# A two-layer graph and expert kernel: the joint between attention and the first expert reordered

**Profile.** One profiled execution on the slowest core, in us unless ns is written; L12 is line 12 of the kernel. 1 busy time (PEld: TensorE's weight loads), 2 busy tenths in 40 slices (PEclk: granted clock), 3 DMA queues, 4 the chain that ended last, 5 costly groups with the idle time before them and its releaser, 6 DMA issues.

```text
span 946.2 us, 15022 instructions
## 1 busy us (share of the span) xinstructions
PE 936.6 (99%) x5315; PEld 841.1 (89%) x5315; DVE 702.7 (74%) x1320; ACT 501.4 (53%) x841; POOL 8.5 (1%) x28
## 2 busy tenths in 40 slices
PE   9999999999999999999999999999999999999998
PEld 8899888888888888888888888888888888888886
DVE  8998877777677866777677867776777767786774
ACT  7774655555545545555555455454555554555542
POOL 1000100000000000000000000000000000000000
PEclk9999999999999999999999999999999999999999
DMA  6200272222222222222222222232222222222201
GB/s 169 59 1 1 68 176 80 76 69 90 90 89 68 70 85 89 89 72 79 71 89 89 88 67 67 88 89 89 70 78 74 89 89 85 70 67 89 89 23 55
DMA packets 54386, 74.06 MB, mean 78 GB/s; under 512 B 2816, under 2 KB 35712, under 8 KB 54233
## 3 DMA queue, kind: packets, MB, share of 16 engines
q1 hardware_dynamic: 54308, 73.65, 25.4%
q10 hardware_dynamic: 50, 0.05, 0.0%
HBM read 72.41 MB, written 1.28 MB: 78 GB/s over the span
## 4 chain that ended last, share of the span: by engine, by line
PE 94%; DVE 4%; ACT 1%; issue 1%; DMA 0%; SPq 0%; DVEq 0%
PE y_ps L1090 16%; PE y_ps L1091 16%; PE y_ps L1092 16%; PE r_ps L1090 14%; PE r_ps L1091 14%; PE r_ps L1092 14%; PE y_ps L1107 3%; DVE oh_src L691 1%; PE y_ps L1201 1%; DVE oh_dst L695 1%; PE r_ps L1101 0%; DVE stats L777 0%; DVE acc L992 0%; DVE ex_lin L833 0%; DVE wg_lo L742 0%
## 5 line engine op out<-in xcount | busy, mean ns | idle before, releaser
L1090 PE MATMUL y_ps<-w_hi,h_hi 128*125 128x512 f32 x640 | 252.8, 395 | 0.0
L1091 PE MATMUL y_ps<-w_lo,h_hi 128*125 128x512 f32 x640 | 251.8, 393 | 0.0
L1092 PE MATMUL y_ps<-w_hi,h_lo 128*125 128x512 f32 x640 | 251.2, 392 | 0.0
L945 DVE TENSOR_TENSOR h_lo<-g,h_hi 128x314 fp32r<-128x314 f32 (+1 forms) x192 | 114.2, 595 | 143.2 <-ACT h_hi L539 143.2
L1092 PEld LDWEIGHTS y_ps<-w_hi,h_lo 128*125 128x125 f32 x640 | 118.5, 185 | 30.2
L1090 PEld LDWEIGHTS y_ps<-w_hi,h_hi 128*125 128x125 f32 x640 | 118.9, 186 | 9.4 <-ACT g L584 0.2
L1091 PEld LDWEIGHTS y_ps<-w_lo,h_hi 128*125 128x125 f32 x640 | 118.9, 186 | 8.9
L1090 PE MATMUL r_ps<-s_hi,wt_hi 128*128 128x314 f32 x372 | 114.5, 308 | 0.0
L1091 PE MATMUL r_ps<-s_lo,wt_hi 128*128 128x314 f32 x372 | 114.4, 307 | 0.0
L1092 PE MATMUL r_ps<-s_hi,wt_lo 128*128 128x314 f32 x372 | 114.1, 307 | 0.0
L572 ACT ACTIVATE wt_hi<-t_raw 128x1024 fp32r<-128x1024 f32 x62 | 65.8, 1061 | 87.8 <-DVE t_raw L968 87.7
(11 more groups left out here) (177 smaller groups left out, 1584.4 us busy)
## 6 DMA issues: line engine op xcount, KB each, us to landing
w_raw<-in_w SPq DMA_DIRECT2D x128, 512.0 KB, 3.5
b_all<-in_b SPq DMA_DIRECT2D x1, 1920.0 KB
acc<-in_x SPq DMA_DIRECT2D x1, 1200.0 KB
out_x<-acc SPq DMA_DIRECT2D x5, 240.0 KB
xt_raw<-in_w_gnn SPq DMA_DIRECT2D x1, 1024.0 KB, 11.8
xn<-in_a_vec SPq DMA_DIRECT2D x2, 240.0 KB
xn<-in_b_w SPq DMA_DIRECT2D x1, 240.0 KB
b_all<-in_b SPq DMA_DIRECT2D x1, 80.0 KB
```

Of the source, the lines that this page charges most:

```text
L945: dve.tensor_tensor(h_lo[q % 2][:, tile, cols], g[:, tile, cols], h_hi[q % 2][:, tile, cols].bitcast(F32), ALU.subtract).then_inc(h_ready, 1)
L1090: pe.matmul(out_ap, lhs[0], rhs[0], start=start, stop=False, skip_group_check=onto)
L1091: pe.matmul(out_ap, lhs[0], rhs[1], start=False, stop=False, skip_group_check=onto)
L1092: return pe.matmul(out_ap, lhs[1], rhs[0], start=False, stop=stop, skip_group_check=onto)
```

**Timings so far.**

| | before |
|---|---|
| time, median of 3 runs | 948.14 us (947.98 to 948.48) |
| profiled execution, its time | 947.96 us |
| profiled execution, its span | 946.2 us |
| granted TensorE clock, mean of the span | 1.000 |
| TensorE busy | 936.6 us, 99% |
| VectorE busy | 702.7 us, 74% |
| ScalarE busy | 501.4 us, 53% |
| TensorE busy within 70 to 80 / 90 to 100 / 100 to 110 us | 9.26 / 9.61 / 8.61 us |
| TensorE busy within 110 to 200 us | 90.00 us |

**Computes.**

```python
edge_index = jnp.stack([src, dst])                    # 10,000 edges, 625 nodes, width 512
x = x + gnn(layernorm(x), edge_index, W, b_w, a, b_a)
x = x + ffn(layernorm(x)[None], rw, rb, w1, b1, w2, b2)[0]

# gnn
h = nodes @ W + b_w
e = leaky_relu((h @ a[:512])[dst] + (h @ a[512:])[src] + b_a)
w = exp(e)
denom = segment_sum(w, dst)
out = segment_sum((w / denom[dst])[:, None] * h[src], dst)

# ffn: soft tree of depth 3 over 8 experts, hidden width 2048
for d in range(3):
    p = sigmoid(x @ rw[off:off + n].T + rb[off:off + n])
    leaf = (leaf[:, :, None] * stack([1.0 - p, p], axis=2)).reshape(n_tok, 2 * n)
h = gelu(einsum("nd,edh->neh", x, w1) + b1)
y = einsum("neh,ehd->ned", h, w2) + b2
out = einsum("ned,ne->nd", y, leaf)
```

**Patch.**

- Counts: in the last two steps, block 2 moves from the group whose chunks are split (step 18 first, step 19 last) into the group that runs both steps in the middle. ScalarE makes `attn_hi` of block 0 before it takes block 2's counts.
- VectorE makes two weight pieces (`front_lo(2, 3)`) before the last counts, not after the transpositions.
- The transposition of block 2 (NB + 2) stands ahead of the last fifth of block 4's attention; ScalarE normalizes block 1 before it copies block 0 to `xt_raw`; VectorE makes `xt_lo` of block 0 after, not before, block 3's layernorm.
- The first classic product (u = 0) runs its eight matmuls on `xt_hi`, then the transposition of block 3, then its four matmuls on `xt_lo`; before, it began when `xt_lo` of block 2 was there.
- The classic products come in the order 0, 2, 4, 1, 3, 5, 6, 7, and u = 3, 4, 5, 6, 7 write other banks; outputs of the first slice stand between 5, 6 and 7.
- Token sums are split in other places: 0 and 1 before the tree's Exp, 2 and 3 behind the second classic step; the leaf probabilities, the output weights' rest and two token sums' rests come later on VectorE.

The diff, cut to its core:

```diff
@@ -267,7 +267,9 @@
         FRONT_LO = [wb_lo[s][:, 2 * t:2 * t + 2, :, :] for s in range(2) for t in range(2)] + [w2_lo[0][:, t, :] for t in range(2)]
 
         TRANSPOSED = [r_ps[:, bank, :] for bank in (0, 1, 2, 0, 1, 1, 0, 2, 1)] + [y_ps[:, 3, :]]
-        CLASSIC_OUT = [r_ps[:, 0, :], r_ps[:, 1, :], r_ps[:, 2, :], y_ps[:, 4, :], y_ps[:, 3, :]] + [r_ps[:, b, :] for b in range(3)]
+        CLASSIC_OUT = [r_ps[:, 0, :], r_ps[:, 1, :], r_ps[:, 2, :], y_ps[:, 3, :], y_ps[:, 2, :], y_ps[:, 4, :],
+                       r_ps[:, 0, :], r_ps[:, 1, :]]
+        CLASSIC_ORDER = (0, 2, 4, 1, 3, 5, 6, 7)
         AGG = ((y_ps[0:TB, 0, 0:DA], r_ps[0:TB, 1, 0:DB]), (y_ps[0:TB, 1, 0:DA], r_ps[0:TB, 0, 0:DB]),
                (y_ps[0:TB, 2, 0:DA], r_ps[0:TB, 2, 0:DB]), (y_ps[0:TB, 3, 0:DA], y_ps[0:TB, 4, 0:DB]),
                (y_ps[0:TB, 0, 0:DA], y_ps[0:TB, 1, 0:DB]))
@@ -495,13 +497,17 @@
             exponentials(3)
             take_counts(2, 1)
             exponentials(4)
+            attention_hi(0)
             take_counts(2, 2)
-            attention_hi(0)
             take_counts(2, 3)
...
 
+            def token_sum_hi(i):
+                act.wait_ge(s_ready, i + 1)
+                act.activation(s_hi[:, i, :, :], s_raw[:, i, :, :], ACT.Copy).then_inc(s_hi_ready, 1)
+
             def take_logits(hf):
                 act.wait_ge(router_done, hf + 1)
                 n0, w = HALVES[hf][0], min(HALVES[hf][1], N - HALVES[hf][0])
@@ -513,8 +519,8 @@
 
             second_normalize(0)
             transposed_hi(NB)
+            second_normalize(1)
             transposed_raw(NB)
-            second_normalize(1)
             transposed_hi(NB + 1)
             second_normalize(2)
             transposed_raw(NB + 1)
@@ -527,9 +533,11 @@
             transposed_hi(NB + 4)
             transposed_raw(NB + 3, NB + 4)
             take_logits(1)
+            token_sum_hi(0)
+            token_sum_hi(1)
 
             act.wait_ge(tree_done, 1)
-            act.activation(e_neg[:], y_ps[0:TB, 2, 0:8 * NB].rearrange("p (b n) -> p b n", b=NB), ACT.Exp,
+            act.activation(e_neg[:], y_ps[0:TB, 4, 0:8 * NB].rearrange("p (b n) -> p b n", b=NB), ACT.Exp,
                            scale=-1.0).then_inc(e_neg_ready, 1)
 
             def hidden_hi(e, q, part):
@@ -551,7 +559,7 @@
 
                 pair = e * (3 * QP) + 3 * q
                 if classic:
-                    act.wait_ge(classic_done, 4 * q + 4)
+                    act.wait_ge(classic_done, CLASSIC_ORDER.index(4 * q + 3) + 1)
                     act.activation(g[:, 1, HW:NT], CLASSIC_OUT[4 * q + 3][:, 0:HW], ACT.Gelu,
                                    bias=b1_now[:, 2 * q + 1:2 * q + 2]).then_inc(gelu_done, 1)
                 else:
@@ -578,21 +586,16 @@
 
             def classic_step(q):
                 for hf in range(2):
-                    act.wait_ge(classic_done, (1, 3, 5, 6)[2 * q + hf])
+                    act.wait_ge(classic_done, CLASSIC_ORDER.index(4 * q + hf) + 1)
                     if q >= 1:
...
                     hidden_hi(0, q, hf)
-                if q == 0:
-                    for i in range(3):
-                        act.wait_ge(s_ready, i + 1)
-                        act.activation(s_hi[:, i, :, :], s_raw[:, i, :, :], ACT.Copy).then_inc(s_hi_ready, 1)
-                else:
-                    output_weights_hi(0, q)
-                    act.wait_ge(classic_done, 4)
+                if q == 1:
+                    act.wait_ge(classic_done, CLASSIC_ORDER.index(3) + 1)
                     weights_hi(0, 2)
-                act.wait_ge(classic_done, 4 * q + 3)
+                act.wait_ge(classic_done, CLASSIC_ORDER.index(4 * q + 2) + 1)
                 if q >= 1:
                     act.wait_ge(h_ready, 3 * q)
                 act.activation(g[:, 1, 0:HW], CLASSIC_OUT[4 * q + 2][:, 0:HW], ACT.Gelu,
@@ -640,9 +643,10 @@
             act.wait_ge(b1_ready, 1)
             classic_step(0)
             tile_b(0, 0, classic=True)
-            act.wait_ge(s_ready, 4)
-            act.activation(s_hi[:, 3, :, :], s_raw[:, 3, :, :], ACT.Copy).then_inc(s_hi_ready, 1)
             classic_step(1)
+            token_sum_hi(2)
+            output_weights_hi(0, 1)
+            token_sum_hi(3)
             for q in range(CLASSIC, QP):
                 step(0, q)
             with act.Fori(1, E - 1) as e:
@@ -843,6 +847,7 @@
                 add_lower(2, jb)
                 add_upper(2, jb)
 
+            front_lo(2, 3)
             last_counts(0)
             weights(0)
             last_counts(1)
@@ -889,9 +894,9 @@
             denominators(1, 3)
             second_layernorm(1)
             second_layernorm(2)
-            transposed_lo(NB, from_raw=True)
             denominators(3, 4)
             second_layernorm(3)
+            transposed_lo(NB, from_raw=True)
             transposed_lo(NB + 1, from_raw=True)
             transposed_lo(NB + 2)
             denominators(4, 5)
@@ -1054,24 +1059,24 @@
                 dve.wait_ge(p_done[3], done)
                 dve.tensor_tensor(z_b[:, 0:HW], u2[:], r_ps[:, 1, 0:HW], ALU.add).then_inc(c12_ready, 1)
 
-            front_lo(2, 3)
             token_sums()
             front_lo(4, 5)
+            token_sum_lo(0)
+            token_sum_lo(1)
             hidden_lo(0, 0, 0)
             hidden_lo(0, 0, 1)
-            leaf_probabilities()
-            for i in range(3):
-                token_sum_lo(i)
             hidden_lo(0, 0, 2)
-            token_sum_lo(3)
             weight_differences(0, 2)
...
             hidden_lo(0, 1, 1)
-            output_weights_lo(0, 1)
             for part in range(3):
                 weights_lo_part(0, 2, part)
+            token_sum_lo(2)
+            output_weights_lo(0, 1)
+            token_sum_lo(3)
+            leaf_probabilities()
             for q in range(CLASSIC, QP):
                 step(0, q)
             with dve.Fori(1, E - 1) as e:
@@ -1180,7 +1185,7 @@
             count_steps(14, gr=2, first=True)
             for i in range(15, 18):
                 count_steps(i, gr=2)
-            for part, blocks in (((18,), (2, 3, 4)), ((18, 19), (0, 1)), ((19,), (2, 3, 4))):
+            for part, blocks in (((18,), (3, 4)), ((18, 19), (0, 1, 2)), ((19,), (3, 4))):
                 pe.wait_ge(oh_ready, (part[-1] + 1) * STEP)
                 pe.wait_ge(oh_far_ready, sum(ACT_ROWS[:part[-1] + 1]))
                 for jb in blocks:
@@ -1231,9 +1236,10 @@
             for jb in range(NB):
                 if jb == 2:
                     transpose_block(NB + 1)
+                if jb == 4:
+                    transpose_block(NB + 2)
                 m = attend(4, jb, (0, 1))
             m.then_inc(agg_done, 1)
-            transpose_block(NB + 2)
 
             def router(hf):
 
@@ -1254,29 +1260,50 @@
                 pe.wait_ge(ffn_vec_in, 48)
                 pe.wait_ge(logits_ready, 2)
                 for b in range(NB):
-                    m = pe.matmul(y_ps[0:TB, 2, 8 * b:8 * b + 8], logits[:, b * TB:(b + 1) * TB], select[:],
+                    m = pe.matmul(y_ps[0:TB, 4, 8 * b:8 * b + 8], logits[:, b * TB:(b + 1) * TB], select[:],
                                   start=True, stop=True)
                 m.then_inc(tree_done, 1)
 
-            def classic(q, tile, halves=(0, 1), between=None):
-
-                if tile == 0 and 0 in halves:
-                    pe.wait_ge(front_ready, 2 * q + 2)
-                for hf in halves:
-                    u = 4 * q + 2 * tile + hf
-                    if 1 <= u <= 2 or u == 4:
-                        pe.wait_ge(xt_raw_ready, (4, 3, 0, NB)[u - 1])
-                    elif u == 7:
-                        pe.wait_ge(half_gelu_done, 1)
-                    elif u >= 5:
-                        pe.wait_ge(gelu_done, u - 4)
-                    for k in range(DK):
-                        cols = slice(hf * HW, (hf + 1) * HW)
-                        w = (wb_hi[q][:, 2 * tile + k // 2, k % 2, :], wb_lo[q][:, 2 * tile + k // 2, k % 2, :])
-                        m = product(CLASSIC_OUT[u][:, 0:HW], w, (xt_hi[:, k, cols], xt_lo[:, k, cols]), k == 0, k == DK - 1)
-                        if k == 1 and between is not None:
-                            between()
-                    m.then_inc(classic_done, 1)
+            def classic(u, between=None):
+
+                q, tile, hf = u // 4, u // 2 % 2, u % 2
+                cols = slice(hf * HW, (hf + 1) * HW)
+                pe.wait_ge(front_ready, 2 * q + tile + 1)
+                if u == 1:
+                    pe.wait_ge(xt_raw_ready, 4)
+                elif u == 2:
+                    pe.wait_ge(xt_raw_ready, 3)
+                elif u == 3:
+                    pe.wait_ge(xt_raw_ready, NB)
+                elif u == 4:
+                    pe.wait_ge(y_added, 3)
+                elif u == 5:
+                    pe.wait_ge(e_neg_ready, 1)
+                elif u >= 6:
+                    pe.wait_ge(gelu_done, u - 5)
```

(64 more changed lines are left out.)

**After the run.** Run time stayed within half a per cent, down by 0.21%.

| | before | after |
|---|---|---|
| time, median of 14 runs each | 948.09 us (947.95 to 948.48) | 946.05 us (945.77 to 946.26) |
| ratio after to before | | 0.9979, 95% interval 0.9972 to 0.9986 |
| profiled execution: time, span | 947.96, 946.2 us | 946.26, 944.5 us |
| TensorE busy | 936.6 us | 937.8 us |

The account below looks back on a forecast made before the run. TensorE was taken to bound the kernel, busy 99% of the span and without a gap from 110 us on. The terms 1.9 + 0.15 - 0.15 gave about 1.9 us, so 946.2 us, range 945.5 to 947.3.

Parts of the forecast that it names:

- The term that was sized too high: At the joint of attention and first product: the product starts at about 99.8 instead of 101.69 us, winning 1.9 us.
- The subtraction that was not needed: At the router behind the first product: its wait for block 4's sum, near 102.1 us, may give back 0.1 to 0.2 us.
- The 0.74 us wait ahead of the attention: TensorE's wait for `attn_hi`: gives only about 0.15 us, as block 0's counts wait for the last one-hot, ending at 74.52 us.
- The new order of products: Behind the joint: the order only needs to keep TensorE fed; no gain of its own was counted.
- The way to slower: VectorE's late rests end 4 us after the first Strassen step wants them: 1.9 us lost, about 950.2 us; slower: 0.05.

**Why the prediction was right.**

**The main cause.** The first expert product starts 1.65 us earlier (100.04 instead of 101.69 us), because the chain that leads to it became shorter: block 2's transposition stands ahead of the last fifth of the attention and no longer behind it, block 1's normalization no longer waits for a copy on ScalarE, and the product begins on `xt_hi` and no longer waits for `xt_lo`. From block 0's transposition to the product it was 7.09 us and is 5.41. TensorE shows no gap from there to its last matmul, which starts 1.78 us earlier (939.71 instead of 941.49 us), so the start passes through to the end. With these three put back together, and all the rest of the change left in, the stretch was 7.08 us again and the kernel took 947.84 us, 1.79 us more than the changed one's 946.05, of a gain of 2.04.

**Shares of it.** Put back alone, the product that waits for `xt_lo` cost 0.81 us, the transposition behind the last fifth of attention 0.59 us, and the normalization of block 1 behind a copy 0.54 us. Their sum, 1.94, is close to the 1.79 of all three together: they are links of one chain between TensorE and ScalarE, each with hardly any slack.

**The term that was sized too high.** The prediction gave the start of the product 1.9 us, as it would come at 99.8 us, when `xt_hi` would be ready and the attention at its end. Measured from block 0's transposition it was 1.68 us, 0.2 us less. The attention was near its end as forecast (its next matmul was due near 99.83 us, by the starts of those before). What failed is the hand-over from `xt_hi`: ScalarE began it at 99.31 us and ended it at 99.90, not 99.8, and the product started 0.14 us behind that end. This wait of about 0.2 us is not shown as idle, but the distance from the start of `xt_hi` to the product is 0.73 us here and 0.74 us in the run where the wait is shown (block 2's transposition put back behind the attention).

**The subtraction that was not needed.** The prediction took 0.1 to 0.2 us off because the router's first half might wait for block 4's sum. The sum ended at 101.98 us and the router began at 102.30, with no wait: this step failed. A further 0.13 us were won behind the start, which the prediction did not have (from the first product to the first Strassen sum it was 29.05 us before, 130.74 - 101.69, and 28.92 after, 128.96 - 100.04). With the early start's three parts put back it was 28.92 us as well (130.78 - 101.86), so these 0.13 us belong to the moves behind the joint; which of them was not isolated. The main term was too high, the subtraction needless and the 0.13 us missing (1.68 for the joint, 0.12 for the counts and 0.13 behind make 1.93 of the 2.04 us); that these errors cancel, so that the time came within 0.2 us of the forecast, is luck.

**The 0.74 us wait ahead of the attention.** The prediction said that it would give about 0.15 us, since the last one-hot (made at 74.6 us) holds the counts, and VectorE paces the attention behind them. With the counts' order put back alone the wait returned at 0.74 us and the time was 946.24 us, 0.19 more, where the single runs of the two kernels overlap. Most of that wait had just changed place: TensorE now waits 0.19 us for the one-hot, and its counts end at 79.23 us (74.69 + 4.54) instead of 78.70 (before, the last run of counts began at 65.00 and took 13.70 us). The two profiles laid side by side would have shown no gain at all there (block 0's counts are taken at 76.03 and 76.02 us), since this execution began the counts' last run 0.13 us later. Measured from that beginning it is 10.90 against 11.02 us, a gain of 0.12 us, near the forecast.

**The new order of products.** The prediction gave it no gain, only the task of keeping TensorE fed. With the old order put back alone the kernel took 947.08 us, 1.03 more, with a wait of 0.74 us for block 4's `xn`. With the new order but without the early start it was 947.84, within 0.2 us of the kernel before (948.04 beside it), and the new counts are in these 0.2 us too. So the order wins next to nothing by itself, and half of the gain hangs on it: one more product between the router and block 4's transposition covers a normalization that became exposed when everything ahead of it moved. The prediction kept to the general condition and did not name this hand-over.

**The way to slower.** The prediction's way to a slower kernel was that VectorE's late splits come after the first Strassen step wants them. They did not show: VectorE's slack ahead of the first Strassen sum fell from 2.82 to 1.52 us and TensorE never waited for it. Nor is the fall due to the splits: with the old order of products and the splits still late the slack was 2.75 us.

TensorE's busy time rose by 1.2 us (936.6 to 937.8) while the kernel became faster. The Trainium skill, "Perfetto Trace Analysis", section "Identifying the Most-Contended Engine", says that matmul busy share is not a good measure of how close a kernel is to its bound, since matmuls are pipelined. This trace agrees: the share stayed at 99%, and the start of one product told the gain. The Trainium skill, "Perfetto Trace Analysis", section "Optimization Strategy", advises to find the gaps on the limiting engine and what ends them. In the trace before, these gaps are the three waits of 0.74, 0.40 and 1.39 us; the first of them was worth 0.1 to 0.2 us.

**What to carry to other kernels.**

When one engine is busy to the end, look for the few waits left and ask of each what chain ends it: a wait that is paced by another engine's chain (0.74 us, worth 0.1 to 0.2) is not worth its length, and one that is a plain latency behind the engine's own work (1.39 us) can be covered by moving that work ahead of something independent. A product made of split operands can begin on the part that is ready first. After an earlier start, check the next hand-over: it may need another piece of independent work in front of it, or half the gain turns into a new wait.

**What the runs showed that was not expected.**

The idle time that the profile shows is not what a wait of TensorE costs, as it is counted from a modelled end. By the distance of starts, less the usual distance (0.24 us between pairs of attention matmuls, 0.15 us between those of the products), the wait for block 4's `xn` shown as 0.74 us lost 0.90, and the one for block 1's `xn` shown as 0.40 us lost 0.56 (from 96.07 to 96.87 us, with block 1's normalization put back). And the changed kernel, whose profile shows none, still waits in the joint: 0.10 us ahead of block 1's transposition (96.26 to 96.60 us), 0.11 us ahead of block 2's (98.28 to 98.63) and 0.21 us ahead of the first product (99.59 to 100.04). The chain of ScalarE and TensorE still paces this stretch, and by these figures some 0.4 us, an estimate, are left in it. It also accounts for what the parts cost alone: 0.56 - 0.10 is 0.46 us, against 0.48 between starts and 0.54 in time for the normalization.

The start of the same stage lay between 64.94 and 65.28 us in eight profiled executions, though nothing ahead of it was changed, so differences of 0.1 us are to be read from a start within the same execution and not from the span's start.
